# Gating stage of an attention and mixture-of-experts layer: a root, the normalisations and a turn stand elsewhere in the chunk

**Profiler page.** The page is one execution under the profiler, slowest core; times in us unless marked ns, Lnnn a source line. Parts: engine busy times, 40 slices in busy tenths (PEclk is TensorE's granted clock), DMA queues, the critical chain, the costliest instruction groups (busy, mean ns, idle before and its releaser), DMA issues. The chain is left out here.

```text
span 1469.4 us, 22852 instructions
## 1 busy us (share of the span) xinstructions
PE 1285.6 (87%) x7857; PEld 650.4 (44%) x7857; DVE 1197.5 (81%) x2812; ACT 798.6 (54%) x1130; POOL 277.3 (19%) x282
## 2 busy tenths in 40 slices
PE   6776379999999999999999999999577739999997
PEld 3433112333333333333333333332166638999997
DVE  5997679999999989999999999994067737888886
ACT  3443303666666666666666666667535434554542
POOL 3555430011010010110010110101233420211121
PEclk9888656999999999999999999999888859999998
DMA  4578454213113112121130130000346531334230
GB/s 147 162 213 255 144 123 74 67 35 87 31 30 87 31 53 63 31 82 35 50 96 26 35 88 9 8 16 9 109 135 196 170 106 66 122 98 152 94 98 24
DMA packets 119120, 126.90 MB, mean 86 GB/s; under 512 B 15452, under 2 KB 101599, under 8 KB 119008
## 3 DMA queue, kind: packets, MB, share of 16 engines
q1 hardware_dynamic: 115424, 117.00, 27.5%
q0 software_dynamic: 3584, 8.47, 1.6%
HBM read 83.02 MB, written 48.38 MB: 89 GB/s over the span
## 5 line engine op out<-in xcount | busy, mean ns | idle before, releaser
L656 ACT ACTIVATE probs<-scores 128x1024 f32<-128x1024 f32 (+3 forms) x640 | 539.0, 894 | 320.4 <-PE scores L549 319.6
L711 DVE TENSOR_REDUCE part_max<-ring 128x1 f32<-128x512 f32 x768 | 478.0, 683 | 24.7 <-PE ring L579 23.1
L579 PE MATMUL ring<-k_stack,q_stack 96*128 96x512 bf16 (+3 forms) x1280 | 406.6, 363 | 45.0 <-DMA k_stack<-pieces_d 30.0
L549 PE MATMUL scores<-q_stack,k_stack 99*128 99x512 bf16 (+3 forms) x1280 | 339.3, 349 | 2.4 <-ACT probs L656 1.6
L565 PE MATMUL out_p<-probs,v_s 128*32 128x512 f32 (+3 forms) x2560 | 299.8, 540 | 0.5 <-POOL probs L761 0.3
L579 PEld LDWEIGHTS ring<-k_stack,q_stack 96*128 96x128 bf16 x1280 | 114.9, 97 | 350.3 <-DVE part_max L711 147.7
L761 POOL TENSOR_SCALAR_AFFINE_SELECT probs<-probs 128x512 f32<-128x512 f32 x128 | 81.4, 636 | 773.4 <-ACT probs L656 773.4
L705 DVE CUSTOM_DVE_ANT_0 scratch<-ring,mask_s 128x384 f32<-128x384 f32 (+2 forms) x384 | 195.0, 550 | 17.2 <-issue 16.5
L549 PEld LDWEIGHTS scores<-q_stack,k_stack 99*128 99x128 bf16 x1280 | 112.8, 98 | 175.7 <-issue 65.2
L195 PE MATMUL psP<-xT,wqk_s 128*128 128x512 f32 x128 | 72.2, 728 | 35.4 <-ACT xT L234 30.9
L1425 PE MATMUL psY<-w_hi,h_hi 128*128 128x256 f32 x320 | 91.0, 284 | 0.0
(11 more groups left out here) (116 smaller groups left out, 1498.4 us busy)
## 6 DMA issues: line engine op xcount, KB each, us to landing
w_whole<-w SPq DMA_DIRECT2D x16, 1024.0 KB, 6.5
q_stack<-pieces_d SPq DMA_DIRECT2D x192, 64.0 KB, 2.9
k_stack<-pieces_d SPq DMA_DIRECT2D x192, 64.0 KB, 2.9
v_d<-vt SPq DMA_DIRECT2D x8, 1024.0 KB, 4.4
v_s<-v_d SPq DMA_DIRECT2D x8, 1024.0 KB, 6.1
o_d<-o_s SPq DMA_DIRECT2D x32, 256.0 KB, 2.2
p_o<-o_d SPq DMA_DIRECT2D x8, 1024.0 KB, 6.1
slots_d<-no_row SPq DMA_DIRECT2D x1, 5200.0 KB, 30.0
```

Of the source, the lines that this page charges most:

```text
L549: last = nc.tensor.matmul(scores[p][:, hh, off:CHUNK], k_stack[i][0:KROWS, kb // TPC, j, kb % TPC * P:(kb % TPC + 1) * P], q_stack[i][0:KR ...
L579: last = nc.tensor.matmul(slot[:, h * w:(h + 1) * w], q_stack[i][0:SROWS, qt // TPC, j + h, qt % TPC * P:(qt % TPC + 1) * P], k_stack[i][0 ...
L656: nc.scalar.activation(probs[n % NPROB][:, 2 * p:2 * p + 2, off:CHUNK], scores[p][:, :, off:CHUNK], ACT.Exp, scale=SCALE).then_inc(exp_don ...
L711: nc.vector.tensor_reduce(part_max[:, qt, j, t:t + 1], ring[m % 3][:, 0:w], axis=AX.X, op=ALU.max).then_inc(ring_read, 1)
```

**Timings so far.**

| | before |
|---|---|
| median of 3 runs | 1468.92 us (1464.8 to 1473.62) |
| profiled execution, time and span | 1471.45 us, 1469.4 us |
| TensorE busy over the span | 1285.6 us (87%) |
| VectorE busy | 1197.5 us (81%) |
| ScalarE busy | 798.6 us (54%) |
| GpSimd busy | 277.3 us (19%) |
| mean granted TensorE clock | 0.928 |

**Task.**

```python
# y: attention output divided by the softmax sums, [tokens, 256]
r = x + y @ W_proj + b_proj
x1 = (r - mean(r)) / sqrt(var(r) + eps)          # first root
logits = x1 @ gate_w.T                           # [tokens, 8]
probs = softmax(logits)
expert = argmax(probs)
mask = one_hot(expert)
ranks = cumsum(mask, axis=0) - 1                 # slot = rank within the expert, dropped at capacity 640
# dispatch x1 to slots; later: x = layernorm(x1 + experts(x1))
```

**Modification.** On ScalarE, the second root of a chunk leaves `deviations` and stands in the next chunk, behind its first copy; the copies of tiles 1 and 2 move ahead of the plain rows that they stood behind. On VectorE, `normalise(n, 2)` stands ahead of `norm_plain`, `normalise(n + 1, 0)` ahead of `choose`, and `norm_chunk` ahead of `place`. On TensorE, the turn of the next chunk's tile 0 stands ahead of the gate's logits. No instruction is added or taken away in the kernel's text.

```diff
--- before.py
+++ after.py
@@ -1004,10 +1004,11 @@
                 turn_x1(n - 1, 1 - i)
                 turn_y(n, 3)
                 project(n, 2)
+                if h_next is not None:
+                    turn_o(n + 1, 1 - i, h_next, 0)
                 gate_logits(n - 1)
                 project(n, 3)
                 if h_next is not None:
-                    turn_o(n + 1, 1 - i, h_next, 0)
                     turn_o(n + 1, 1 - i, h_next, 1)
                 rank_chunk(n - 1)
 
@@ -1038,9 +1039,11 @@
                 act.wait_ge(y_turned, TPC * n + t + 1)
                 nc.scalar.activation(yT[t % 2][:], psB[:], ACT.Copy).then_inc(yT_ready, 1)
 
-            def deviations(n, i):
+            def first_root(n, i):
                 act.wait_ge(mv_ready, TPC * (n + 1))
                 nc.scalar.activation(std[i][:], mv[i][:, :, 1], ACT.Sqrt, bias=eps_s[:]).then_inc(std_ready, 1)
+
+            def second_root(n, i):
                 act.wait_ge(var_step, 2 * (n + 1))
                 nc.scalar.activation(std2[i][:], var2[i][:], ACT.Sqrt, bias=eps_s[:]).then_inc(std2_ready, 1)
 
@@ -1064,22 +1067,24 @@
 
             def both(n, i, h_before):
                 copy_yT(n, 0)
+                second_root(n - 1, 1 - i)
+                copy_yT(n, 1)
                 plain_rows(n - 1, 1 - i, h_before, (0, 1))
-                copy_yT(n, 1)
+                copy_yT(n, 2)
                 plain_rows(n - 1, 1 - i, h_before, (2, 3))
-                copy_yT(n, 2)
                 copy_x1T(n - 1)
                 copy_yT(n, 3)
                 exponentials(n - 1)
-                deviations(n, i)
+                first_root(n, i)
 
             for t in range(TPC):
                 copy_yT(0, t)
-            deviations(0, 0)
+            first_root(0, 0)
             for k in range(0, NC3 // 2 - 1):
                 both(2 * k + 1, 1, k)
                 both(2 * k + 2, 0, k)
             both(NC3 - 1, 1, NC3 // 2 - 1)
+            second_root(NC3 - 1, 1)
             copy_x1T(NC3 - 1)
             plain_rows(NC3 - 1, 1, NC3 // 2 - 1, range(TPC))
             exponentials(NC3 - 1)
@@ -1191,19 +1196,20 @@
 
             def both(n, i, h, last=False):
 
+                normalise(n, 2)
                 norm_plain(n - 1, 1 - i)
-                normalise(n, 2)
                 residual(n, i, 0)
                 normalise(n, 3)
                 residual(n, i, 1)
                 residual(n, i, 2)
+                if not last:
+                    normalise(n + 1, 0)
                 choose(n - 1)
                 residual(n, i, 3)
                 if not last:
-                    normalise(n + 1, 0)
                     normalise(n + 1, 1)
+                norm_chunk(n, i, h)
                 place(n - 1, 1 - i)
-                norm_chunk(n, i, h)
 
             normalise(0, 0)
             normalise(0, 1)
```

**Effect.** Change in run time: -0.7%.

| | before | after |
|---|---|---|
| median | 1471.28 us (6 runs) | 1459.14 us (1457.8 to 1463.81, 6 runs) |
| ratio to before | | 0.993, 95% interval 0.9906 to 0.9954 |
| profiled span | 1469.4 us | 1455.7 us |
| TensorE busy over the span | 1285.6 us | 1275.6 us |

The kernel is 12.1 us faster by the medians, about 0.7%. With three further runs the median of before is 1471.28 us instead of 1468.92. Of the 13.7 us between the profiled spans, 10.0 us are busy time of TensorE, though it executes the same matmuls.

What follows compares the result with a forecast made beforehand. No engine is always busy; a loop through TensorE, ScalarE and VectorE bounds the stage. Eight or nine us of idleness plus 1.4 us of tail, about 10 us, and two of clock gave 1457 us, range 1449 to 1465.

Steps and rivals of the forecast that it cites:

- The copy's wait behind the root goes: Changed loop: TensorE's 2.4 us wait per chunk for ScalarE's copy goes; tile 2's turn then waits about 2.0 us.
- Idleness falls by 1.2 to 1.4 us a chunk: TensorE in the changed loop: idleness from 3.2 to about 2.0 us a chunk, eight or nine us over seven chunks.
- The clock gives two microseconds: TensorE after its idle stretch: a shorter gap keeps more at 2.4 GHz, up to 1 us a chunk, two in all.
- The tail behind the last chunk: End of the stage: the last norm, no longer behind the place work, gives about 1.4 us.
- The way to slower: y_s of tile 2 holds TensorE 3.2 us, longer low clock costs 0.8 us a chunk: about 1474 us; slower had 0.04.

**Why the prediction was right, and where it went wrong.**

The forecast was 1457 us in a range of 1449 to 1465 us, about 12 us off, faster by over 0.5% with 0.8. Measured were 1459.14 us, 12.1 us below before. The total was right; its division was not: it had about 10 us of waiting time and 2 us of clock, and that the total came out so close is luck.

**Main cause.** The gain is mostly TensorE's clock. The stage works in chunks. Before, TensorE idled for 0.84 us and soon after for 2.40 us in each chunk, and ran the next microseconds at a granted 0.50 (1.2 GHz), in all of the last six chunks (a mean of 0.87 or 0.88 over four of them, 0.78 over two). After, the clock fell in three of the six (0.88) and stayed at 1.00 in the others. In the seven chunks between the first and the last first root, the granted clock rose from 0.84 to 0.95 and TensorE's busy time for the same matmuls fell from 81.26 to 72.24 us, 9.0 of 12.8 us. Without the first of these chunks, in which GpSimd held a VectorE instruction before and not after, it is 7.1 of 8.1 us. The proof is a run that left all orders of the kernel before alone and only filled TensorE's two idle stretches with turns that nobody reads: the clock went to 1.00 and the kernel took 1460.33 us beside 1469.77 us, 9.4 us off, while the root still waited 2.89 us for its input. The Trainium skill says in TensorE: Matmul & The Clock Gate, Part 1, "the default state is throttled, and activity releases the throttle"; these two runs agree, with 0.84 unfilled and 1.00 filled.

**The copy's wait behind the root goes: right.** The prediction said that ScalarE's copy would no longer hold TensorE for 2.4 us, and that TensorE's turn of tile 2 would then wait about 2.0 us for its input y_s, which VectorE gives only behind the norm and the place work. It waits 2.08 us.

**Idleness falls by 1.2 to 1.4 us a chunk: wrong.** TensorE's waits ahead of its turns of y_s fell from 3.2 to 2.8 us a chunk. The walk through the new order had missed that the turn of tile 1, with the copy out of the way, waits 0.66 us for its own y_s, which VectorE gives only behind the last residual. All idle time of TensorE fell by 3.8 us in the seven chunks (24.82 to 21.05 us), not by the eight or nine that the sum had, and 2.7 of these 3.8 us lie in the first chunk. A term that the sum lacked is GpSimd's addition of the bias, which in two of after's chunks held the VectorE instruction that computes `wanted` for 1.1 us longer than usual.

**The clock gives two microseconds: the step that failed.** The prediction saw the 0.50 after the idle stretch and took a shorter stretch to keep "up to 1 us a chunk", two in all. It was 9.0 us of busy time: the shorter waits did not shorten every fall of the clock a little, they took it away altogether in four of the seven chunks. The two errors cancelled in the sum. The rows for it were at hand: in before, a tile's projection took 1.91 us at a granted 0.50 and 1.03 us at 1.00, and the chunks at 0.87 or 0.88 took 14.6 to 14.7 us where those at 0.78 took 15.5 and 15.9.

```profile
1111.10 1.91 PE L958 MATMUL psC<-wproj_s,yT 128*128 128x256 f32 x4
...
1117.31 1.03 PE L958 MATMUL psC<-wproj_s,yT 128*128 128x256 f32 x4
```

**The tail behind the last chunk: near.** 1.4 us were expected from the last norm, no longer behind the place work. From the last first root to the last slot index it was 12.74 us before and is 11.61 after, 1.1 us.

**The way to slower did not happen.** It had TensorE held at tile 2 for 3.2 us with a longer low clock; the hold is 2.08 us, and the clock is low in fewer chunks.

**Which part of the change does it.** No single one. With ScalarE's part alone the kernel took 1462.61 us beside 1472.02. With the root put back ahead of the copy and all else as changed, it took 1460.64 us. With the place work back ahead of the norm, 1463.28 us; with tile 0 of the next chunk late again, 1464.86 us. These four had a granted clock of 0.91 to 0.96 over these chunks, against 0.84 before. With both orders filled and the clock at 1.00, the new order brought 3.2 us (1457.09 against 1460.33 us), net of the holds of `wanted`, which take about 1.1 us in each of five chunks there and none in the filled kernel before. In the last chunk, which has no hold in either, the new order saved 1.2 us, the size that the prediction had for every chunk. So by itself it may be worth more than 3.2 us, up to about 8.7 by an estimate from these two figures (3.2 + 5 x 1.1). The clock's gain and the order's can't simply be added up.

**Open.** What the order is worth at the full clock without GpSimd's hold isn't shown. Why the clock fell in three chunks of after and not in the next three isn't shown. The idle time ahead of tile 2's turn was 2.08 us in one that fell and 2.14 us in one that did not, so its length alone doesn't decide.

**What to carry to other kernels.**

Price an idle stretch of TensorE twice: as waiting time, and by what the next matmuls lose if the clock falls; read the second from the same matmuls at both levels in the trace of the kernel before. Where an order is changed, compare busy time as well as waits, since a gain that shows as busy time with the same instructions is the clock's. Filling the idle stretch with matmuls that nobody reads shows in one run what the clock alone gives, without touching the order. Before two orders are compared by it, look whether an instruction is held in one and not in the other.

**What the runs showed of the hardware.**

A small VectorE instruction with both inputs in SBUF waits inside its own duration for a GpSimd tensor_tensor that runs. In the kernel before it happened once, in the first chunk:

```profile
1076.94 2.34 POOL L1237 TENSOR_TENSOR xb<-p_x,bproj_s 128x1024 f32<-128x1024 f32 x1 [6.87 <-DMA p_x<-x]
...
1077.15 2.15 DVE L1126 TENSOR_TENSOR var<-mv,rstd 128x4 f32<-128x4 f32 x1
```

The line's usual time is 0.16 us; here it ends at 1079.30, GpSimd at 1079.28. In the kernel after, `wanted` was held so in two chunks, in both to about 1.27 us:

```profile
1138.90 2.37 POOL L1243 TENSOR_TENSOR xb<-p_x,bproj_s 128x1024 f32<-128x1024 f32 x1
...
1139.84 0.19 DVE L1161 TENSOR_TENSOR shifted<-psL,top 128x32 f32<-128x32 f32 x1
...
1140.06 1.27 DVE L1163 SCALAR_TENSOR_TENSOR wanted<-shifted,prefer_s 128x32 f32<-128x32 f32 x1
```

The instruction ahead of it, with one input in PSUM, ran during the same addition in its usual 0.19 us. The Trainium skill, SBUF — State Buffer, Who interferes with whom, says that a VectorE instruction with two SBUF inputs contends with a GpSimd instruction that reads SBUF, and that one with at most one such input doesn't, outside the two-port modes; these rows agree. In the eight profiled runs, 19 such VectorE instructions with both inputs in SBUF started during one of these additions, and each ended 0.01 to 0.07 us after it. So chunks at the full clock gained less than they could: the two with the hold take 13.8 and 13.7 us in after, against 13.8 to 14.1 for those with a fall of the clock, and the last one, at 1.00 and without a hold, takes 12.34 us. A run with the bias addition moved away wasn't made.
